# Masked Gram logit: steps of four triples in one PSUM bank each, six buffers instead of three

### Which function is being tuned?

```python
B, F, D = 2048, 40, 128
mask = jnp.triu(jnp.ones((F, F)), k=1)
gram = jnp.einsum('bfd,bgd->bfg', x, x)
logit = jnp.einsum('bfg,fg->b', gram, W * mask)
return logit[:, None]
```

### Which lines change?

A step is four triples, in one PSUM bank, where it was eight triples in two. So a group has four steps, `y` has six buffers of one bank, and there are twelve places with a pair of semaphores each. VectorE does the first step's multiply of a group, the reduction of the group before, and then the other three multiplies. TensorE waits for a free buffer at each piece, and for the data of x still once for each half group. ScalarE waits for the multiplied products in three portions of a group (four, four and one triple) instead of two (eight and one). The loads and GpSimd's halving keep their shapes.

```diff
     PIECE = 512 // D
-    STEP = 2 * PIECE
-    STEPS = 2
+    STEP = PIECE
+    STEPS = 4
+    HALF = 2 * PIECE
...
-    BUFS = 3
+    BUFS = 6
...
-        size = PIECE if g >= QUARTERED else STEP
+        size = PIECE if g >= QUARTERED else HALF
...
                     for k in range(STEPS):
-                        pe.wait_ge(x_loaded[g][k * STEP // PIECE], loaded)
+                        if k * STEP % HALF == 0:
+                            pe.wait_ge(x_loaded[g][k * STEP // PIECE], loaded)
                         freed, times = y_freed(g, k)
                         pe.wait_ge(multiplied[freed], done[times])
...
                       .then_inc(dve_summed[before], 1)
-                    multiply(1)
+                    for k in range(1, STEPS):
+                        multiply(k)
...
-                    for k in range(STEPS):
+                    for k in range(-(-ON_ACT // STEP)):
                         a, b = k * STEP, min((k + 1) * STEP, ON_ACT)
```

More of the change, by code:

```diff
@@ L58, in masked_gram_logit_kernel @@
     assert REST and GROUPS % RING == 0 and RING == 2 * PRODS and PLACES == 2 * BUFS and max(ENDS) <= PIECE
-    assert END + END_ON_DVE == SUMS - (sum(ENDS) - sum(END_ON_ACT)) and APART <= BUFS
+    assert END + END_ON_DVE == SUMS - (sum(ENDS) - sum(END_ON_ACT)) and APART <= BUFS and ON_ACT > HALF
     assert CHUNK <= 128 and LAST <= 128 and EARLY * CHUNK_GROUPS == FINAL - 1 and QUARTERED >= GROUPS - RING
@@ L68, in quarters @@
     def quarters(g):
-        size = PIECE if g >= QUARTERED else STEP
+        size = PIECE if g >= QUARTERED else HALF
         return [(a, a + size, a // PIECE) for a in range(0, G, size)]
     def times_loaded(g, quarter):
-        return g // RING + 1 if quarter * PIECE % STEP == 0 else 1
+        return g // RING + 1 if quarter * PIECE % HALF == 0 else 1
     def place(g, k):
```

### What does the profiler show before the change?

How to read it: one execution, slowest core, us unless ns; L and a number is a source line. 1 busy time by engine, 2 the same in 40 slices (tenths; PEclk the granted TensorE clock), 3 DMA queues, 4 the chain that set the end, 5 groups by cost and what they waited for, 6 DMA issues and landing times.

```text
span 164.6 us, 2610 instructions
## 1 busy us (share of the span) xinstructions
PE 157.0 (95%) x374; PEld 65.6 (40%) x374; DVE 125.9 (77%) x136; ACT 133.7 (81%) x784; POOL 49.9 (30%) x54
## 2 busy tenths in 40 slices
PE   7599999999999999999999999999999999999980
PEld 7334444444444444444333333333333334444420
DVE  1047878888788887888877888887788888878892
ACT  0029889799897998979979888798797887987982
POOL 3002234222342223422234322223342222233340
PEclk9959999999999999999999999999999999999996
DMA  5999999999999999999999999999999999999910
GB/s 144 293 290 290 290 291 290 290 290 290 290 290 290 290 290 290 290 290 290 290 290 290 291 290 290 290 290 290 290 290 290 290 290 291 291 290 292 275 15 0
DMA packets 89811, 44.80 MB, mean 272 GB/s; under 512 B 2432, under 2 KB 89808, under 8 KB 89808
## 3 DMA queue, kind: packets, MB, share of 16 engines
q1 hardware_dynamic: 89656, 44.75, 113.5%
q10 hardware_dynamic: 152, 0.02, 0.1%
HBM read 44.76 MB, written 0.01 MB: 272 GB/s over the span
## 4 chain that ended last, share of the span: by engine, by line
PE 90%; DMA 3%; ACT 3%; DVE 1%; issue 1%; ACTq 1%; DVEq 0%
PE y L212 90%; DMA w_lanes<-in_L_rec_W_dram 3%; ACT products L331 1%; ACT end_products L331 1%; DVE products L297 1%; ACTq L336 1%; PE totals L235 0%; DVE weights L286 0%; PE end_totals L273 0%; DVE end_logits L325 0%; ACTq L331 0%; DVEq L296 0%; ACTq L339 0%; DVEq L285 0%
## 5 line engine op out<-in xcount | busy, mean ns | idle before, releaser
L212 PE MATMUL y<-x_ring,weights 120*120 120x512 f32 x336 | 150.2, 607 | 1.8 <-DVE weights L286 1.8
L297 DVE TENSOR_TENSOR products<-y,x_ring 120x1024 f32<-120x1024 f32 x84 | 102.7, 1222 | 29.6 <-PE y L212 29.2
L331 ACT ACTIVATE products<-products 120x128 f32<-120x128 f32 x378 | 110.9, 295 | 6.0 <-DVE products L297 5.9
L212 PEld LDWEIGHTS y<-x_ring,weights 120*120 120x120 f32 x336 | 58.7, 184 | 88.7 <-issue 64.8
L199 POOL TENSOR_TENSOR products<-products 120x448 f32<-120x448 f32 (+1 forms) x43 | 48.4, 1125 | 109.9 <-DVE products L297 109.8
L331 ACT ACTIVATION_READ_ACCUMULATOR products<-products x378 | 70.7, 187 | 0.0
L331 ACT ACT_TABLE_LOAD x14 | 18.0, 1283 | 22.0 <-DVE products L297 22.0
L306 DVE TENSOR_REDUCE lane_sums<-products 120x448 f32 x42 | 25.6, 609 | 0.0
L240 PE MATMUL y<-zeros 120*120 120x128 f32 x20 | 4.2, 402 | 1.1 <-DVE zeros L278 1.1
L240 PEld LDWEIGHTS y<-zeros 120*120 120x120 f32 x20 | 4.0, 303 | 1.1 <-DVE zeros L278 1.1
L286 DVE TENSOR_TENSOR weights<-w_lanes,mask 120x120 f32<-120x120 f32 x1 | 0.3, 284 | 5.0 <-DMA w_lanes<-in_L_rec_W_dram 5.0
(11 more groups left out here) (15 smaller groups left out, 3.0 us busy)
## 6 DMA issues: line engine op xcount, KB each, us to landing
x_ring<-in_r_x_dram SPq DMA_DIRECT2D x74, 512.0 KB, 7.3
x_ring<-in_r_x_dram SPq DMA_DIRECT2D x20, 256.0 KB, 5.7
x_end<-in_r_x_dram SPq DMA_DIRECT2D x2, 192.0 KB, 4.2
x_end<-in_r_x_dram SPq DMA_DIRECT2D x1, 256.0 KB, 5.5
w_lanes<-in_L_rec_W_dram ACTq DMA_DIRECT2D x3, 6.2 KB
x_end<-in_r_x_dram SPq DMA_DIRECT2D x1, 40.0 KB, 4.6
out_dram<-logits SPq DMA_DIRECT2D x1, 7.5 KB
out_dram<-end_logits SPq DMA_DIRECT2D x1, 0.5 KB
```

The source lines that it names most:

```text
L212: return nc.tensor.matmul(into, weights[:, :], moving, start=True, stop=True)
L297: nc.vector.tensor_tensor(products[:, g % PRODS, a:b, :], y[:, (g * STEPS + k) % BUFS, :, :], x_ring[0:LANES, g, a:b, :], ALU.mult)\
L331: last = nc.scalar.activation(prods[:, j, :], prods[:, j, :], ACT.Copy, accum_out=lane_sums[:, bass.ds(first_sum + j * apart, 1)])
```

### What were the times without the change?

| what | value |
|---|---|
| time, median of 3 runs (lowest to highest) | 166.72 us (166.69 to 167.05) |
| the profiled execution: its own time, its span | 166.72 us, 164.6 us |
| TensorE matmul busy | 157.0 us (95%) |
| ScalarE busy | 133.7 us (81%) |
| VectorE busy | 125.9 us (77%) |
| GpSimd busy | 49.9 us (30%) |
| DMA rate in nearly all slices | 290 GB/s |

### What happened to the run time?

The kernel now needs 5.0% more time.

The changed kernel takes 175.34 us (median of 4 runs, 175.26 to 175.34) where the kernel before takes 166.87 us beside it: a ratio of 1.0504, with a 95% interval of 1.0487 to 1.052. The profiled execution spans 173.6 us (before: 164.6).

What follows compares the result with a forecast made beforehand. VectorE's loop through GpSimd's halving was to set the pace: from 13.3 us, 41 times 3.65 us puts the last multiply's end at 163 us instead of 158.6; with a tail 0.3 us shorter, about 171.0 us, range 167.2 to 174.0.

Steps and rivals of the forecast that it cites:

- one term of the loop: From the end of GpSimd's halving to the start of VectorE's reduction, put at 0.03 us in each group.
- predicted loop of 3.65 us a group: From one group's last multiply to the next: 0.08 + 1.14 + 0.03, 0.52, 0.60 + 0.60 and 0.68 us.
- TensorE with its data, not VectorE, sets the pace before the change: Before the change VectorE waits for TensorE ahead of each group's first multiply; a group takes 3.43 us early, 3.54 later.
- TensorE wasn't short of buffers: The change gives TensorE finer buffers, but it had enough already; no size given.
- Two multiplies of 512 columns instead of one of 1024 cost some 0.1 us a group: On VectorE two issue distances of about 0.60 us replace 1.14; the extra would fit into its idle time.
- The reduction will wait for the halving, and this loop becomes the pace: A 0.68 us multiply covers half the 1.14 us halving; VectorE then stands, and 3.65 us exceeds TensorE's 3.43 and 3.54.
- The first group ends at 13.3 us: Start of the kernel: the first group ends at about 13.3 us, from where 41 loops are counted.
- The tail shrinks by 0.3 us, since ScalarE no longer lags: Behind the last multiply: halving, quartering and two reductions take about 0.3 us less than before.
- The way to the other side: GpSimd halves in 0.9 us once VectorE stands: loop about 3.41 us, TensorE keeps the pace, 166.2 us; faster 0.11.

### Why was the prediction wrong: the mechanism was right, one term of the loop was too small?

The main cause: after the change each group costs VectorE 3.77 us instead of 3.53. Its in-order program reaches the reduction of the group before after a single multiply of 0.68 us, and then stands 0.75 us, until GpSimd's halving of 1.13 us has ended and the reduction has started, with three multiplies still to come before the next halving can start. Moving that one reduction behind the second multiply, with all else as changed, gave 165.92 us instead of 175.34.

The step that failed is one term of the predicted loop of 3.65 us a group: the time from the end of a halving to the start of the reduction, put at 0.03 us. In the trace of the kernel before, VectorE waits for GpSimd only at the very end, where the halvings end at 160.54 us:

```profile
160.57 0.39 DVE L317 TENSOR_REDUCE lane_sums<-products 120x7 f32<-120x224 f32 x1 [0.25 <-POOL products L199]
```

That reduction writes to a fixed address. The reductions in the loop write to an address held in a register, and ahead of each stands a register instruction of VectorE's queue (0.06 us, with 0.05 us behind it), which carries the wait. In the loop after the change the term is therefore 0.14 us, and the group 3.77 us; the other terms came out within 0.02 us. The kernel before has the same 42 instructions, 57 ns each, but there they cost nothing: the one at 83.78 us ran under a multiply that lasted until 84.48. Over 41 groups 0.12 us are 4.9 us, somewhat more than the 4.3 us between the 171.0 expected and the 175.34 measured, since 0.4 us came back outside the profiled span. With VectorE's loop written out, and so with fixed addresses, the term was 0.04 us and a group 3.66 us.

The steps of the prediction one by one:

- TensorE with its data, not VectorE, sets the pace before the change: right. In the timeline of before VectorE waits 0.55 to 0.76 us for TensorE in front of each group's first multiply, from the second group on, and never for GpSimd within the loop. The later pace was read as 3.54 us a group, from one group; from 86 us on it is 3.62 (20 groups between GpSimd's halvings at 86.22 and 158.67). A group loads 1.05 MB, which at 290 GB/s takes 3.62 us, an estimate from the DMA rows of the profile, and TensorE's weight loads wait 14.0 us for x between 60 and 120 us. So the loads very likely hold TensorE there, but no run changed them. A loop of 3.65 us would have been just above that pace.
- TensorE wasn't short of buffers: right as far as it goes. With the finer steps and six buffers, and the reduction behind the second multiply, a group takes 3.43 us, the same as in the early part of the kernel before, and 3.6 us later. That kernel is 0.65% faster than before (interval 0.45% to 0.86%), 1.0 us. Some 0.4 us of this lies outside the profiled span (1.7 us instead of 2.1). Within it, the chain at the end runs through TensorE until 159.4 us and then VectorE, where before it ran through ScalarE's last sums. No run isolates that gain.
- Two multiplies of 512 columns instead of one of 1024 cost some 0.1 us a group: consistent. Four in a row take 2.47 us, 0.60 us from start to start, where one of 1024 columns takes 1.14. The Trainium skill (VectorE: DVE Perf Modes, the section on the TRN2 errata) states (N + 151) / 0.96 ns for a float32 tensor_tensor add, 691 ns for 512 columns; for 1024 the formula gives an estimate of 1224. The traces have 682 and 1222 for these multiplies with one input in PSUM, close to both.
- The reduction will wait for the halving, and this loop becomes the pace: right. VectorE's wait for TensorE fell from 29.2 us ahead of the multiplies to 3.6, and a wait of 30.7 us for GpSimd came in its place. Halving only half of the columns gave 165.72 us; putting the reduction ahead of both multiplies in the kernel before gave 201.3 us.
- The first group ends at 13.3 us: right (13.30), in an execution whose matmuls started slowly. With VectorE's loop written out one execution started faster, and its first group ended at 11.58 us; the prediction had no term for that.
- The tail shrinks by 0.3 us, since ScalarE no longer lags: right. From the last multiply to VectorE's last copy it is 3.51 us instead of 3.79, and the chain ends through VectorE's reductions instead of ScalarE's sums. Another 0.4 us came off outside the profiled span (1.7 us instead of 2.1), which was not foreseen; what it is, no run shows.
- The way to the other side, that GpSimd would halve faster once VectorE stands, fell. Its premise was misread as well: before the change VectorE was not always busy beside the halving. The halving at 82.60 us had run 0.66 of its 1.14 us when VectorE's next multiply started at 83.26. The length doesn't depend on it: 1.133 us on average after the change, 1.137 in the middle of the kernel before, and 1.133 with the reduction ahead of both multiplies, where VectorE stands all the while. The Trainium skill (SBUF — State Buffer, the section on the two separate sides) states that VectorE and a GpSimd operation that reads SBUF block each other on a shared pair of ports when VectorE's instruction has two inputs in SBUF or runs in a two-port mode. The multiply has one input there and one in PSUM, so by that rule neither blocks the other, and these lengths agree.
- The range ended at 174.0 us. It was drawn around the sum without asking how far one term, taken 41 times from a row outside the loop, could be off: 0.1 us a group is 4 us.

### What carries over to other kernels?

When a step is cut finer, look at what the long instruction was hiding: on an in-order engine an instruction that waits for another engine needs enough work ahead of it to cover that engine's whole round trip, and halving the multiply left 0.60 us of cover for a round trip of 1.35 (0.07 to GpSimd, 1.14 for the halving, 0.14 back). Cutting steps and moving the dependent instruction back by one belong together; moving the reduction behind the second multiply was worth 9.4 us here. A loop's sum must take each handover from inside the loop, because a gap that idle time or an overlap hides in the trace before is multiplied by the number of rounds once it lies on the path.

### What did the runs show of the hardware?

A handover from GpSimd to VectorE, from the end of a halving to the start of the reduction, took 0.03 to 0.04 us where the reduction had a fixed address (at the end of the kernel, and in the loop once it was written out). It took 0.14 us in the loop of the changed kernel, where a register instruction for the address stands ahead and carries the wait, and 0.22 us with a second queue instruction ahead, when the reduction came first in the kernel before. From VectorE to GpSimd it took 0.07 to 0.08 us in these loops. GpSimd's halving took 1.13 us for 448 columns and 0.66 for 224; for 448 it was 1.133 us where VectorE stood all the while and 1.137 where it multiplied during part of it.
